# A recommendation tower: sixteen gathered tables as one tensor, gathered in units of 32 samples

**Profile.** How to read it: one execution, slowest core, us unless ns; L and a number is a source line. 1 busy time by engine, 2 the same in 40 slices (tenths; PEclk the granted TensorE clock), 3 DMA queues, 4 the chain that set the end, 5 groups by cost and what they waited for, 6 DMA issues and landing times.

```text
span 123.7 us, 2085 instructions
## 1 busy us (share of the span) xinstructions
PE 107.5 (87%) x724; PEld 95.2 (77%) x724; DVE 81.2 (66%) x198; ACT 78.1 (63%) x197; POOL 77.1 (62%) x83
## 2 busy tenths in 40 slices
PE   6979999959999995739999979999939998787993
PEld 6938878838877884729998969998929996787790
DVE  6499999999884289683207997309995112899411
ACT  4499999989992489470137994328990141898031
POOL 6888787887787878787878777777878750000000
PEclk9999999999999999995899999999996799999999
DMA  2986547357992212121212121121112120000000
GB/s 49 296 176 208 156 114 209 111 145 209 368 323 54 66 42 70 44 62 44 64 42 68 44 58 48 53 58 50 56 42 66 42 72 0 0 0 0 5 0 1
DMA packets 5731, 10.88 MB, mean 88 GB/s; under 512 B 2341, under 2 KB 3365, under 8 KB 5592
## 3 DMA queue, kind: packets, MB, share of 16 engines
q1 hardware_dynamic: 3274, 5.74, 15.7%
q0 software_dynamic: 2432, 4.99, 15.3%
q10 hardware_dynamic: 14, 0.01, 0.1%
HBM read 10.73 MB, written 0.00 MB: 87 GB/s over the span
## 4 chain that ended last, share of the span: by engine, by line
POOL 61%; issue 19%; DVE 7%; PE 7%; DMA 2%; POOLq 1%; ACT 0%; DVEq 0%
POOL rows L286 59%; DVE z L224 7%; DMA rows<-tbl_dram,ids_sb 2%; PE ps_m L398 2%; PE ps_g L381 2%; PE ps_m L425 1%; PE ps_g L398 1%; POOL xt L280 1%; POOLq L113 1%; PE ps_m L328 1%; DVE z L455 1%; PE ps_t L342 0%; ACT h L579 0%; DVE y L460 0%; POOL ident L278 0%
## 5 line engine op out<-in xcount | busy, mean ns | idle before, releaser
L286 POOL DMA_INDIRECT rows<-tbl_dram,ids_sb x76 | 75.1, 988 | 23.0 <-issue 23.0
L224 DVE COPY z<-ps_g 32x56 f32<-32x56 f32 x128 | 32.4, 253 | 13.2 <-PE ps_g L381 11.5
L224 ACT COPY z<-ps_g 32x56 f32<-32x56 f32 (+1 forms) x128 | 32.6, 255 | 9.9 <-PE ps_g L381 8.2
L381 PE MATMUL ps_g<-xt 128*123 128x112 f32 x256 | 30.4, 274 | 1.7 <-DVE z L224 1.4
L381 PEld LDWEIGHTS ps_g<-xt 128*123 128x123 f32 x256 | 28.6, 188 | 3.3 <-DVE z L224 2.0
L478 DVE TENSOR_TENSOR onehot<-ps_g,codes_sb 125x1024 fp32r<-125x1024 f32 (+1 forms) x14 | 20.1, 1479 | 1.7 <-PE ps_g L302 1.7
L342 PE MATMUL ps_t<-ident,rows 128*128 128x128 f32 x80 | 12.7, 278 | 9.2 <-DMA rows<-tbl_dram,ids_sb 9.2
L342 PEld LDWEIGHTS ps_t<-ident,rows 128*128 128x128 f32 x80 | 9.3, 142 | 11.7 <-DMA rows<-tbl_dram,ids_sb 10.9
L320 PE MATMUL ps_m<-onehot,hi 125*128 125x512 f32 x56 | 15.2, 411 | 0.9 <-ACT hi L532 0.9
L547 ACT ACTIVATE distance<-ps_g,codes_sb 125x512 f32<-125x512 f32 x21 | 13.1, 714 | 1.9 <-PE ps_g L302 1.8
L320 PE MATMUL ps_m<-onehot,lo 125*128 125x512 f32 x56 | 13.9, 391 | 0.0
(11 more groups left out here) (36 smaller groups left out, 85.5 us busy)
## 6 DMA issues: line engine op xcount, KB each, us to landing
table<-tbl_dram SPq DMA_DIRECT2D x7, 448.0 KB
rows<-tbl_dram,ids_sb POOLq DMA_INDIRECT x76, 2.5
w1p_sb<-w_pairs_dram SPq DMA_DIRECT2D x1, 1024.0 KB, 6.7
w_sb<-w_dram SPq DMA_DIRECT2D x1, 512.0 KB, 7.7
table<-tbl_dram SPq DMA_DIRECT2D x7, 52.0 KB
rows<-r_dense_x_dram SPq DMA_DIRECT2D x1, 256.0 KB, 5.5
w1d_sb<-w_dense_dram SPq DMA_DIRECT2D x1, 256.0 KB, 4.2
ids_sb<-ids_dram SPq DMA_DIRECT2D x1, 38.0 KB, 1.8
```

Of the source, the lines that this page charges most:

```text
L224: last = copy(dst, src)
L286: pool.indirect_dma_start(out=rows[:, t, f, :], out_offset=None, in_=gathered_tables[f - 1], in_offset=bass.IndirectOffsetOnAxis(ap=ids_sb ...
L381: last = pe.matmul(ps_g[0:GRAM_ROWS, n % 2, g // GPB, at:at + GROUP * COLS], vectors[:, b * ROWS:b * ROWS + GRAM_ROWS], xt[:, b:b + GROUP, ...
```

**Timings so far.**

| what | value |
|---|---|
| measured | 125.46 us (124.69 to 125.51) |
| span of the profiled execution | 123.7 us |
| mean granted clock of TensorE | 0.972 |
| busy: PE / VectorE / ScalarE / GpSimd | 107.5 / 81.2 / 78.1 / 77.1 us |
| gathers | 76, mean 988 ns |
| copy from `ps_g` to `z`, VectorE | 128, mean 253 ns |
| first copy from `ps_g` begins | 43.63 us, after 1.99 us of idle time |
| move of a chunk of 512 columns into `xt`, VectorE | 0.69 us |

**Reference program.**

```python
e = jnp.stack([tbl_0[ids[:, 0]], ..., tbl_25[ids[:, 25]]], axis=1)   # [512, 26, 128]
combined = jnp.concatenate([e, r_dense_x[:, None, :]], axis=1)       # [512, 27, 128]
interact = jnp.einsum('bfd,bgd->bfg', combined, combined)
z = interact[:, TRIU_I, TRIU_J]                                      # 351 pairs
h = jnp.concatenate([z, r_dense_x], axis=1)                          # [512, 479]
h = jnp.maximum(h @ W_top1 + b_top1, 0.0)                            # 512
h = jnp.maximum(h @ W_top2 + b_top2, 0.0)                            # 256
y = h @ W_top3
```

**Modification.** Three of the gathered tables ("wide") are still gathered one table and 128 samples at a time, for all tiles, and come first (12 gathers). The other sixteen lie one behind the other in one tensor, put together on the host; VectorE adds each table's first row to the ids. One gather then fetches 32 samples of four tables, and four gathers make one unit of 32 samples (64 gathers). A unit is one chunk: four transposes and one move. Chunks 0 to 6 are turned during the hot stage. A list, `ORDER`, sets the order of turns, Gram units and layers on all three engines. The dense vectors come in transposed and are copied into `xt` by ScalarE; the pads of the second half of `xt` are zeroed before the first Gram unit. Layer 1 of tiles 0 to 2 uses only `ps_m`, two blocks a bank, and is evacuated differently for it.

```diff
+STREAMED = 16
+WIDE = TABLES - HOT - STREAMED
...
+UNIT = GPU * GROUP
+ALL_UNITS = BATCH // UNIT
+BLOCKS = P // UNIT
+PER_UNIT = STREAMED // BLOCKS
+CHUNKS = WIDE + ALL_UNITS
+EARLY = HOT
+
+ORDER = (
+    ("gram", 0), ("gram", 1), ("turn", 4), ("gram", 2), ("gram", 3), ("turn", 5), ("gram", 4),
+    ("layer 1", 0), ("turn", 6), ("gram", 5), ("layer 2", 0), ("turn", 7), ("layer 3", 0), ("gram", 6),
+    ("gram", 7), ("turn", 8), ("layer 1", 1), ("turn", 9), ("gram", 8), ("layer 2", 1), ("gram", 9),
+    ("layer 3", 1), ("turn", 10), ("gram", 10), ("turn", 11), ("gram", 11),
+    ("layer 1", 2), ("turn", 12), ("gram", 12), ("layer 2", 2), ("turn", 13), ("gram", 13),
+    ("layer 3", 2), ("turn", 14), ("gram", 14), ("turn", 15), ("gram", 15),
+    ("layer 1", 3), ("layer 2", 3), ("layer 3", 3),
+)
...
             def move_chunk(copy, k):
+                if k < WIDE:
+                    return copy(xt[:, :, FIRST_WIDE + k], ps_t[:, k % 2, :])
+                first = (k - WIDE) * UNIT
+                return copy(xt[:, first:first + UNIT, FIRST_STREAMED:FIRST_HOT],
+                        ps_t[:, k % 2, :].rearrange("d (f s) -> d s f", s=UNIT))
...
             sp.dma_start(codes_sb[:], codes).then_inc(codes_landed, 16)
             load_table(0)
             load_table(1)
-            sp.dma_start(rows[:, :, DENSE, :], r_dense_x.rearrange("(t p) d -> p t d", p=P)).then_inc(dense_landed, 16)
+            sp.dma_start(streamed_ids_sb[:], streamed_ids).then_inc(streamed_ids_landed, 16)
+            sp.dma_start(first_rows_sb[:], first_rows).then_inc(streamed_ids_landed, 16)
+            sp.dma_start(dense_sb[:], dense_t).then_inc(dense_landed, 16)
...
-            for t in range(TILES):
-                for c in range(CHUNKS):
-                    for f in chunk_slots(c):
-                        if f != DENSE:
-                            pool.indirect_dma_start(
-                                out=rows[:, t, f, :], out_offset=None, in_=gathered_tables[f - 1],
-                                in_offset=bass.IndirectOffsetOnAxis(ap=ids_sb[:, t, f - 1:f], axis=0),
-                            ).then_inc(rows_landed[t][c], 16)
+            for w in range(WIDE):
+                for t in range(TILES):
+                    pool.indirect_dma_start(
+                        out=wide_rows[:, w, t, :], out_offset=None, in_=wide_tables[w],
+                        in_offset=bass.IndirectOffsetOnAxis(ap=wide_ids_sb[:, w, t:t + 1], axis=0),
+                    ).then_inc(wide_landed[w], 16)
+            pool.wait_ge(streamed_rows_ready, 1)
+            for n in range(ALL_UNITS):
+                for k in range(PER_UNIT):
+                    pool.indirect_dma_start(
+                        out=rows[:, n, k, :], out_offset=None, in_=streamed_table,
+                        in_offset=bass.IndirectOffsetOnAxis(ap=streamed_rows_sb[:, n, k:k + 1], axis=0),
+                    ).then_inc(unit_landed[n], 16)
...
+            def gram(n):
+
+                if n == 0:
+                    pe.wait_ge(hot_xt_act, (HOT + 1) // 2)
+                    pe.wait_ge(hot_xt_dve, HOT // 2)
+                    pe.wait_ge(dense_xt, 1)
+                if n % (ALL_UNITS // 2) == 0:
+                    pe.wait_ge(pads_zeroed, 2)
+                pe.wait_ge(xt_dve, chunks_to(WIDE + n, 0))
+                pe.wait_ge(xt_act, chunks_to(WIDE + n, 1))
+                if n >= 2:
+                    pe.wait_ge(z_dve, n - 1)
+                    pe.wait_ge(z_act, n - 1)
...
+                if i == 0:
+                    dve.wait_ge(streamed_ids_landed, 32)
+                    dve.tensor_tensor(streamed_rows_sb[:], streamed_ids_sb[:],
+                                      first_rows_sb[:, None, :].broadcast_to([P, ALL_UNITS, PER_UNIT]),
+                                      ALU.add).then_inc(streamed_rows_ready, 1)
                 cut_lo(i)
...
+            move_even(HOT - 1)
+            dve.memset(xt[:, BATCH // 2:BATCH, VECTORS:ROWS], 0.0).then_inc(pads_zeroed, 1)
...
+            move_odd(HOT - 1)
+            act.wait_ge(dense_landed, 16)
+            act.copy(xt[:, :, DENSE], dense_sb[:]).then_inc(dense_xt, 1)
```

More of the change, by code:

```diff
@@ L46 @@
 HOT_DVE_STEPS = ((0, 2), (2, HOT_DVE))
-GATHERED = TABLES - HOT
+STREAMED = 16
+WIDE = TABLES - HOT - STREAMED
 DENSE = 0
-FIRST_HOT = 1 + GATHERED
+FIRST_WIDE = 1
+FIRST_STREAMED = FIRST_WIDE + WIDE
+FIRST_HOT = FIRST_STREAMED + STREAMED
 WARM_UP = (6, 5)
@@ L65 @@
 UNITS = GROUPS // GPU
[L66 to L71, removed]
+UNIT = GPU * GROUP
[13 more added lines that the diff above has]
+)
 H1, H2 = 512, 256
 N1, N2 = H1 // P, H2 // P
-L2_ORDER = (0, 2, 1, 3)
+L1_DVE = ((0, 1), (0, 2))
+L1_ACT = ((2, 3), (1, 3))
+L2_ORDER = ((0, 1, 2, 3), (0, 2, 1, 3))
 def pair_row(i, j):
@@ L108, in slot_tables, with build @@
     hot = [f for f, rows in enumerate(row_counts) if rows == HOT_ROWS][:HOT]
-    return [f for f in range(TABLES) if f not in hot], hot
-def build(nc, r_dense_x, ids, hot_ids, codes, second, gathered_tables, hot_tables, w1_pairs, w1_dense, w2, w3, b1, b2, out):
+    gathered = [f for f in range(TABLES) if f not in hot]
+    return gathered[:WIDE], gathered[WIDE:], hot
+def build(nc, dense_t, wide_ids, streamed_ids, first_rows, hot_ids, codes, second, wide_tables, streamed_table, hot_tables,
+          w1_pairs, w1_dense, w2, w3, b1, b2, out):
     with ExitStack() as ctx:
@@ L132, in build @@
         distance = sb("distance", [HOT_P, HOT_ACT, BATCH])
-        rows = sb("rows", [P, TILES, FIRST_HOT, D])
+        wide_rows = sb("wide_rows", [P, WIDE, TILES, D])
+        rows = sb("rows", [P, ALL_UNITS, PER_UNIT, D])
+        dense_sb = sb("dense_sb", [D, BATCH])
         xt = sb("xt", [P, BATCH, ROWS])
@@ L168, in build @@
         dense_landed = sem("dense_landed")
+        dense_xt = sem("dense_xt")
         w1_landed = sem("w1_landed")
@@ L172, in build @@
         second_landed = sem("second_landed")
-        rows_landed = [[sem(f"rows_landed_{t}_{c}") for c in range(CHUNKS)] for t in range(TILES)]
+        wide_landed = [sem(f"wide_landed_{w}") for w in range(WIDE)]
+        unit_landed = [sem(f"unit_landed_{n}") for n in range(ALL_UNITS)]
         ident_zeroed = sem("ident_zeroed")
@@ L193, in build, with chunks_to @@
         y_stored = sem("y_stored")
[L195 to L200, removed]
+        def chunks_to(k, parity):
+            return len([x for x in range(k + 1) if x % 2 == parity])
         def move_chunk(copy, k):
[L204 to L207, removed]
+            if k < WIDE:
[3 more added lines that the diff above has]
+                        ps_t[:, k % 2, :].rearrange("d (f s) -> d s f", s=UNIT))
         def move_hot(copy, i):
@@ L225, in move_gram, with l1_block, opens_bank @@
             return last
-        def l1_block(n):
-            return ps_m[:, n, 0:P] if n < 2 else ps_g[:, 0, n - 2, 0:P]
+        def l1_block(t, n):
+            if t == TILES - 1:
+                return ps_m[:, n, 0:P] if n < 2 else ps_g[:, 0, n - 2, 0:P]
+            return ps_m[:, n // 2, (n % 2) * P:(n % 2 + 1) * P]
+        def opens_bank(t, n):
+            return t == TILES - 1 or n % 2 == 0
         def l2_block(m):
-            return ps_m[:, m, P:2 * P]
+            return ps_m[:, m, 2 * P:3 * P]
         l3_row = ps_m[0:1, 0, BANK - P:BANK]
[L236 to L242, removed]
         block = ctx.enter_context(nc.Block())
@@ L322, in look_up, with transpose_chunk @@
                 last.then_inc(looked_up, 1)
+            def transpose_chunk(k):
+                if k < WIDE:
+                    pe.wait_ge(wide_landed[k], 16 * TILES)
+                else:
+                    pe.wait_ge(unit_landed[k - WIDE], 16 * PER_UNIT)
+                if k >= 2:
+                    pe.wait_ge(xt_act if k % 2 else xt_dve, k // 2)
+                for i in range(BLOCKS):
+                    src = wide_rows[:, k, i, :] if k < WIDE else rows[:, k - WIDE, i, :]
+                    last = pe.transpose(ps_t[:, k % 2, i * P:(i + 1) * P], src, ident[:])
+                last.then_inc(transposed, 1)
@@ new lines, in gram @@
+            def gram(n):
[10 more added lines that the diff above has]
+                    pe.wait_ge(z_act, n - 1)
+                for g in range(GPU):
+                    b = n * UNIT + g * GROUP
+                    at = (g % GPB) * GROUP * COLS
+                    last = pe.matmul(ps_g[0:GRAM_ROWS, n % 2, g // GPB, at:at + GROUP * COLS],
+                                     vectors[:, b * ROWS:b * ROWS + GRAM_ROWS], xt[:, b:b + GROUP, 0:COLS], start=True, stop=True)
+                last.then_inc(gram_done, 1)
@@ new lines, in layer_1, with pairs @@
+            def layer_1(t):
+                dense = dense_sb[:, t * P:(t + 1) * P].rearrange("d (g q) -> d q g", q=GROUP)
+                def pairs(n, c):
+                    return pe.matmul(l1_block(t, n), w1p_sb[:, c, n * P:(n + 1) * P], z[:, t % 2, c, :],
```

(188 more changed lines are left out.)

22 lines of the change are left out of this document (15 added, 7 removed).

**After the run.** Slower: a run takes 8.9% more time than it did.

The changed kernel took 137.01 us (135.65 to 140.62, five runs) against 125.37 us before (124.69 to 125.51, five runs): 1.089 times the time before, with a 95% interval of 1.085 to 1.093. The forecast was 119.0 us.

A forecast was written before the change was run, and what follows sets the result against it. GpSimd's 76 serial gathers were taken to bound the kernel: last landing 102.5 + 0.5 + 0.7 + 1.95 + 2.3 + 8.5 = 116.5 us, plus 1 us lateness and 1.7 us outside the span, predicted 119.0 us, range 117.2 to 121.8 us.

The forecast's parts named there:

- That GpSimd's gathers bound the kernel, that their number stays and that the last is ready near 102.5 us: GpSimd: 76 gathers before and after, prepared one after another, the last landing within 1 us of 102.5 us.
- That only one Gram unit is left behind the last gather: End of kernel: only unit 15 waits for the last landing; transposes 0.5, move 0.7, Gram 1.95, copies and fold 2.3 us.
- the 8.5 us counted: Tail: from the first product of layer 1 on pairs to the end of the span, unchanged at 8.5 us.
- 4.25 us were counted: Behind the last landing: Gram unit 15 at 1.95 us, then eight copies and a fold at 2.3 us in all.
- That TensorE clears 56 us of work by 99.5 us, with 3 us of slack and 1 us of lateness at the end: TensorE before unit 15: fifteen Gram units 29 us, twelve turns 6 us, three tiles of layers some 7 us each.
- the 7.5 us between the two rows: Profile rows of the kernel before, holding one turn too, from which a tile's layers were priced at some 7 us.
- That the Gram stage starts at 43.5 us: TensorE's first Gram: near 41.7 us before, taken as 43.5 us since it waits for the dense copy and the pads.
- The way in which it could end slower: TensorE's clock at 0.81 for the 60 us stage: 56 us of work takes 69 us, time about 128 us; slower: 0.03.

**Why the prediction was wrong.**

**The main cause.** The new order makes the late stage a chain through three engines in place of a stream on TensorE: Gram unit (the products of 32 samples), eight copies of it into `z`, move of the next unit's rows into `xt` after their turn (its four transposes), next Gram unit. The changed kernel took 137.0 us; with the turns of six units put one Gram unit earlier in the list, and nothing else, it took 122.3 us against 125.3 us of the kernel before. These 14.7 us are more than the 11.6 us that the change cost. About 11 us of them are TensorE's waits, above all those before the last six Gram units (0.80 to 2.31 us each, 9.9 us in the profiled execution). The other 3.4 to 3.8 us are granted clock: with products of no use laid into these six waits, each fill about as long as the wait, the kernel took 133.2 us, 3.8 us less than 137.0 us and 3.4 us less than 136.6 us, the median of the three shortest of its five runs. The late turn and the place of the move were also told apart: with TensorE's order left alone and only the moves of units 10, 11, 14 and 15 put ahead of the copies, the kernel took 128.0 us, so the place of the move is 9.0 us of the 14.7 us.

**That GpSimd's gathers bound the kernel, that their number stays and that the last is ready near 102.5 us: right for GpSimd.** The last gather starts at 100.08 us, against 99.96 us before, and with 2.5 us from issue to landing its rows are there at 102.6 us. But the gathers stopped being the bound: they leave the chain of waits with a landing at 40.0 us.

**That only one Gram unit is left behind the last gather: right for what needs its rows, wrong for what was left.** When the rows landed at 102.6 us, TensorE still had Gram units 12 to 15 and most of layer 1 of the third tile before it; Gram unit 12 started at 108.66 us. The tail was priced well: from the first products of layer 1 on pairs to the end it was 8.44 us for the 8.5 us counted. From the start of the last Gram unit to those products it was 4.6 us in the kernel with the six turns earlier, where 4.25 us were counted.

**That TensorE clears 56 us of work by 99.5 us, with 3 us of slack and 1 us of lateness at the end: the step that failed.** TensorE reached the last Gram unit at 125.0 us; by the forecast, with its 1 us of lateness, it was 104.7 us. The work was summed as if it were one stream. The sum of its products was good: with the six turns earlier, TensorE spent 60.2 us from the first Gram unit to the start of the last, 3.7 us of them waiting and 56.5 us on the work. Single terms were off and made up for each other: Gram units follow each other by 1.7 to 1.8 us, not 1.95 us, the layers of a tile take 7.7 us, not 7 us, since the 7.5 us between the two rows leave out layer 3, and the turn of unit 15 is counted both in the 56 us and behind the last landing. What was not read is the order in which the products wait for the other engines. The list in the diff showed it: turn 14, Gram 14, turn 15, Gram 15, and the same list drives VectorE and ScalarE, which make the moves alternately: the engine that has to move what turn 15 made first makes its eight copies of Gram 14 into `z`. The kernel before shows both prices, 8 copies of 0.25 us and a move of 0.69 us. The turn itself runs beside the copies, so such a unit costs Gram 1.95 + copies 2.25 + move 0.7 = 4.9 us where 2.4 us were counted (Gram 1.95 and turn 0.5). In a kernel with the same late order (only the waits for rows taken out of the table lookups, an execution of 134.98 us) Gram units 10 and 11 started 5.0 us apart. In the kernel before, all chunks of a tile were moved before its first Gram unit, and the next tile's turns stood far ahead of their use. The Trainium skill, "PSUM — Partial Sum Buffer", section "Engine vs sequencer instructions", says that the queues of ScalarE and VectorE are strictly first in, first out. The trace agrees: VectorE's move started at 95.17 us, after its copies of 92.92 to 95.14 us, though the transposes that it moves had ended at 93.73 us, and TensorE's next Gram unit started at 95.92 us.

**That the Gram stage starts at 43.5 us: 3 us short.** It started at 46.5 us in the kernel with only the six turns moved, whose first part is the changed kernel's, and at 48.9 us in the changed kernel's own trace, where the clock was 0.84 between 38.0 and 48.9 us. It is late since products of the table lookups wait for gathered rows of units (1.8 us twice in the kernel that started at 46.5 us) and the first Gram unit for the pads of the second half of `xt` (2.43 us). This was no main cause. With the waits for rows taken out of the lookups the first unit started at 45.5 us, the clock fell there (two units in 6.33 us, not 3.66 us), and the kernel took 137.5 us; with the turns earlier as well it took 122.6 us, no better than the 122.3 us of the turns alone.

**What is left once the order is mended.** With the turns earlier the last Gram unit started at 106.65 us, against the forecast's 104.7 us, and the span was 119.8 us against 117.5 us. TensorE, which was to be through at 99.5 us, was 7.2 us late: 3 us are the start, 3.2 us are waits on copies and moves between 48 and 94 us (0.43, 0.56, 0.53, 0.87 and 0.84 us), 0.46 us is the wait before the last unit and 0.5 us is work. The 3 us of slack taken for such waits were too few for the start and the waits together.

**The way in which it could end slower was half right.** It named a clock that falls to 0.81 because TensorE idles a little in every unit of 5 us, the time of four gathers, for the whole stage; that made about 128 us. The clock did fall, to 0.50 between 93 and 98 us, but behind waits for moves and not for gathers, and not for the whole stage. By the run with the waits filled it cost 3.4 to 3.8 us, not the 13 us between 56 and 69 us, and the waits themselves, the larger part, were in no way of ending slower that it named. The Trainium skill, "TensorE: Matmul & The Clock Gate", section "HAM oscillation — how this bites in real kernels", describes a kernel that loses its clock again at each recurring wait for a DMA and advises to arrange the loop so that TensorE stays warm. Here the waits are for another engine's move, and the trace agrees with the advice: with the order mended the mean clock from 88 to 112 us was 1.00.

**What to carry to other kernels.**

When work is cut into finer units, sum not only each engine's work but walk one unit through all engines in the order of their queues: an operation that feeds the next unit must not be queued behind the copies that empty the last one. Here six turns one unit earlier were worth 14.7 us, and putting just the move of four units ahead of the copies 9.0 us. Where a unit can't start before the walk of the last one is done, its period is that walk: here 4.9 us by the prices of the kernel before and 5.0 us measured, against 2.4 us of TensorE's own work. Such a wait may be paid twice, once as time and once as clock.

**What the runs showed that was not expected.**

- Adding 36 products without use to TensorE made the kernel 3.4 to 3.8 us faster (136.6 or 137.0 us, as above, to 133.2 us); twelve before each of the six units, 72 in all or 16.1 us of work, cost about 1 us (137.9 us).
- A gain at the start was lost again as clock: with the waits for rows taken out of the table lookups, two short waits came together at 42 to 45.5 us (1.48 us and 2.43 us), and the clock was 0.57 over 45 to 52 us. The kernel with only the turns of units 10 to 15 earlier kept 1.00 over 38 to 49 us, but the changed kernel, with the same instructions there, had 0.84 over 38 to 48.9 us in its trace; so the fall also comes and goes between executions, and its cause here stays open.
- A wait that the profile puts down to "issue" was a wait for ScalarE's move: in the changed kernel Gram unit 10 started at 90.44 us, the move ended at 90.34 us, and when the move was put first, the wait fell from 1.87 us to 0.72 us.
